# Top-4 weights of 14 of 32 units: copied to their partitions by DMAs from a scratch in HBM instead of products with an expanding tile

## The diff under test

The weights of units 5, 7, ..., 31 (`SENT`, 14 of them) are no longer made by TensorE. Once per launch TensorE transposes the weights `ww` a second time, not split in two parts (8 transposes more), ScalarE copies the two tiles of 64 x 512 to SBUF, and the SP queue stores them in a scratch `w_d` in HBM. For each unit of `SENT` four DMAs then read one row of 512 values each and write it to 32 partitions, into one of four SBUF buffers; VectorE reads this buffer instead of a PSUM bank. The other 18 units (`MADE`) are made as before, and take the three PSUM banks in turn.

```diff
+SENT = tuple(u for u in range(5, 32, 2))
+MADE = tuple(u for u in range(32) if u not in SENT)
...
+        wTf = [hsb[0:64, 0, 0:512], eb[0:64, 0:512]]
+        sent_to = [part_of(L1 + 8, 512 * i, 512) for i in range(4)]
...
+        w_d = nc.dram_tensor("w_d", (2, 64, 512), F32, kind="Internal").ap()
...
+            for i, u in enumerate(SENT):                       # the SP queue
+                b, g = 2 * (u // 4) + u % 2, u % 4 // 2
+                if i < 2:
+                    sp.wait_ge(wTf_copied, i + 1)
+                    sp.dma_start(w_d[i], wTf[i]).then_inc(w_stored, 16)
+                if i == 0:
+                    sp.wait_ge(w_ab_ready, 4)
+                if i < 2:
+                    sp.wait_ge(w_stored, 16 * i + 16)
+                if i >= 4:
+                    sp.wait_ge(weighted, SENT[i - 4] + 1)
+                for m in range(4):
+                    sp.dma_start(sent_to[i % 4][32 * m:32 * m + 32, :],
+                                 w_d[g, 4 * b + m:4 * b + m + 1, :].broadcast_to([32, 512])).then_inc(sent_in[i % 4], 16)
...
             gelu(3, 3)                                         # ScalarE
+            for g in range(2):
+                act.wait_ge(wTf_out, g + 1)
+                copy(wTf[g], ps[0:64, g, :], wTf_copied)
             with act.Fori(4, UNITS, 4) as u:
...
                 dve.wait_ge(gelu_done, u + 1)                  # VectorE
-                dve.wait_ge(spread_out, u + 1)
+                if u in SENT:
+                    k = SENT.index(u)
+                    dve.wait_ge(sent_in[k % 4], 64 * (k // 4) + 64)
+                    made = sent_to[k % 4]
+                else:
+                    k = MADE.index(u)
+                    dve.wait_ge(spread_out, k + 1)
+                    made = ps[:, SPREAD[k % 3], :]
                 b = hg[:, 512 * d:512 * d + 512]
-                V.tensor_tensor(b, b, ps[:, SPREAD[u % 3], :], ALU.mult).then_inc(weighted, 1)
+                V.tensor_tensor(b, b, made, ALU.mult).then_inc(weighted, 1)
...
             def spread_weights(u):                             # TensorE
-                wait(pe, weighted, u - 2)
+                k = MADE.index(u)
+                if k >= 3:
+                    pe.wait_ge(weighted, MADE[k - 3] + 1)
                 b, g = unit(u)
-                mm(ps[:, SPREAD[u % 3], :], expand[:, b * P:(b + 1) * P], wTs[:, 512 * g:512 * g + 512],
+                mm(ps[:, SPREAD[k % 3], :], expand[:, b * P:(b + 1) * P], wTs[:, 512 * g:512 * g + 512],
                    start=True, stop=True).then_inc(spread_out, 1)
...
                 ins.then_inc(wT_out, 1)
+                pe.wait_ge(gelu_done, g + 1)
+                for s in range(4):
+                    at = 256 * g + 64 * s
+                    ins = nc.tensor.transpose(ps[0:64, g, s * P:(s + 1) * P], ww[:, at:at + 64], ident[:])
+                ins.then_inc(wTf_out, 1)
...
                 for v in (u + 3, u + 4):
-                    if v < UNITS:
+                    if v in MADE:
                         spread_weights(v)
                 for v in (u, u + 1):
                     project(v, last=v >= UNITS - 4)
+                if u == 0:
+                    pe.wait_ge(wTf_copied, 2)
```

More of the change, by code:

```diff
@@ L306, in build @@
         spread_out = sem("spread_out")
+        wTf_out = sem("wTf_out")
+        wTf_copied = sem("wTf_copied")
+        w_stored = sem("w_stored")
+        w_d = nc.dram_tensor("w_d", (2, 64, 512), F32, kind="Internal").ap()
+        sent_in = [sem(f"sent_in{i}") for i in range(4)]
         weighted = sem("weighted")
```

## What the kernel has to compute

```python
def _ssinf3(x, P, C, W1, b1, W2, b2, G1, g1b, G2, g2b):   # S, R, M, K = 8, 16, 64, 4; H = 32
    z = jnp.einsum('nd,sdr->nsr', xf, P)
    scores = jnp.einsum('nsr,smr->nsm', z, C)
    topv, topi = jax.lax.top_k(scores, K)
    w = jax.nn.softmax(topv, axis=-1)
    ...
    h = jax.nn.gelu(jnp.einsum('nsr,nskrh->nskh', z, W1g) + b1g)
    yl = jnp.einsum('nskh,nskhr->nskr', h, W2g) + b2g
    comb = jnp.einsum('nskr,nsk->nsr', yl, w)
    ...
    out = jax.nn.gelu(comb @ G1 + g1b) @ G2 + g2b
```

## Where the time went without the edit

| quantity | value |
|---|---|
| time, median of 3 (lowest to highest) | 639.46 us (639.08 to 639.89) |
| time of the profiled execution, and its span | 640.0 us, span 638.2 us |
| busy over the span | PE 618.0 us (97%), PEld 520.5, DVE 534.1, ACT 426.3, POOL 7.6 |
| DMA | 201.20 MB, mean 315 GB/s |
| window 615 to 620 us: busy | PE 5.00 of 5.00 us, DVE 3.58, ACT 2.81, granted PE clock 1.00, DMA share 0.00 |

### Profiler output for the unedited kernel

How to read it: one execution, slowest core, us unless ns; L and a number is a source line. 1 busy time by engine, 2 the same in 40 slices (tenths; PEclk the granted TensorE clock), 3 DMA queues, 4 the chain that set the end, 5 groups by cost and what they waited for, 6 DMA issues and landing times.

```text
span 638.2 us, 9289 instructions
## 1 busy us (share of the span) xinstructions
PE 618.0 (97%) x3493; PEld 520.5 (82%) x3493; DVE 534.1 (84%) x513; ACT 426.3 (67%) x423; POOL 7.6 (1%) x17
## 2 busy tenths in 40 slices
PE   7899999999999999999999999999999999999997
PEld 4678888887878888888888888888888887986664
DVE  5998999998889988888888888888888885585774
ACT  5776888888567677677777677667767760451463
POOL 1000000000000000000000000000000000000000
PEclk9999999999999999999999999999999999999899
DMA  8996999997769999999999999999999993673000
GB/s 322 415 427 252 400 372 380 368 387 292 289 248 338 380 356 370 376 361 365 347 380 356 360 373 358 366 364 354 370 359 379 341 383 154 223 263 153 1 3 26
DMA packets 22786, 201.20 MB, mean 315 GB/s; under 512 B 2790, under 2 KB 3430, under 8 KB 8171
## 3 DMA queue, kind: packets, MB, share of 16 engines
q1 hardware_dynamic: 22762, 200.89, 81.2%
HBM read 200.48 MB, written 0.39 MB: 315 GB/s over the span
## 4 chain that ended last, share of the span: by engine, by line
PE 77%; DVE 10%; ACT 6%; DMA 3%; issue 2%; SPq 1%; POOL 0%; DVEq 0%; ACTq 0%
PE ps L1306 20%; PE ps L1308 20%; PE ps L1307 20%; DVE wlo L801 4%; ACT whi L464 3%; PE ps L1631 3%; DMA raw<-stream_d 3%; PE ps L1564 2%; PE ps L1738 2%; PE ps L1746 1%; PE ps L1755 1%; PE ps L1370 1%; DVE wlo L869 1%; DVE yb L996 1%; ACT whi L470 1%
## 5 line engine op out<-in xcount | busy, mean ns | idle before, releaser
L801 DVE TENSOR_TENSOR wlo<-raw,whi 128x3072 fp32r<-128x3072 f32 (+3 forms) x103 | 333.5, 3239 | 43.1 <-ACT whi L464 42.3
L464 ACT ACTIVATE whi<-raw 128x3072 fp32r<-128x3072 f32 (+2 forms) x104 | 279.4, 2687 | 59.2 <-PE ps L1308 59.2
L1306 PE MATMUL ps<-whi,xTh 128*128 128x512 f32 (+2 forms) x470 | 184.1, 392 | 4.1 <-DVE wlo L869 1.7
L1307 PE MATMUL ps<-wlo,xTh 128*128 128x512 f32 (+2 forms) x470 | 178.0, 379 | 0.0
L1308 PE MATMUL ps<-whi,xTl 128*128 128x512 f32 (+2 forms) x470 | 177.9, 379 | 0.0
L1306 PEld LDWEIGHTS ps<-whi,xTh 128*128 128x128 f32 x470 | 88.3, 188 | 23.8 <-DVE wlo L869 2.6
L1308 PEld LDWEIGHTS ps<-whi,xTl 128*128 128x128 f32 x470 | 88.1, 187 | 18.1
L1307 PEld LDWEIGHTS ps<-wlo,xTh 128*128 128x128 f32 x470 | 88.4, 188 | 15.7
L1306 PE MATMUL ps<-whi,oTh 128*128 128x384 f32 x290 | 99.2, 342 | 1.7 <-DVE oTl L1002 1.4
L1308 PE MATMUL ps<-whi,oTl 128*128 128x384 f32 x290 | 97.4, 336 | 0.0
L1307 PE MATMUL ps<-wlo,oTh 128*128 128x384 f32 x290 | 97.4, 336 | 0.0
(11 more groups left out here) (283 smaller groups left out, 529.5 us busy)
## 6 DMA issues: line engine op xcount, KB each, us to landing
raw<-stream_d SPq DMA_DIRECT2D x111, 1536.0 KB, 8.4
raw<-stream_d SPq DMA_DIRECT2D x16, 768.0 KB, 13.6
raw<-stream_d SPq DMA_DIRECT2D x3, 512.0 KB, 6.4
hTs<-rows_d SPq DMA_DIRECT2D x4, 384.0 KB, 10.4
gqm<-rows_d SPq DMA_DIRECT2D x4, 384.0 KB, 10.9
raw<-stream_d SPq DMA_DIRECT2D x1, 1472.5 KB, 6.5
raw<-stream_d SPq DMA_DIRECT2D x1, 1280.0 KB, 6.6
pa<-rows_d SPq DMA_DIRECT2D x3, 384.0 KB, 11.8
```

Source lines behind the costliest of these rows:

```text
L464: nc.scalar.activation(whi[:, k % S, 0:n], raw[:, k % R, 0:n], ACT.Copy).then_inc(hi_ready, 1)
L801: V.tensor_tensor(wlo[:, k % S, 0:n], raw[:, k % R, 0:n], whi[:, k % S, 0:n].bitcast(F32), ALU.subtract).then_inc(lo_ready, 1)
L1306: mm(out, sh, wh, start=first, stop=False, skip_group_check=shared)
L1307: mm(out, sh, wl, start=False, stop=False, skip_group_check=shared)
```

## On the chip

New time over old: 1.0111, so slower.

The changed kernel takes 646.24 us (median of 4 runs, 645.83 to 648.30) where the kernel before takes 639.67 us in the same session. It is 6.6 us slower by the medians; the ratio on record, which is taken over all runs, is 1.0111, with a 95% interval of 1.0088 to 1.0133. The profiled execution took 648.3 us, with a span of 646.3 us, so its trace shows 8.1 us more than the span of 638.2 us before.

A forecast was written before the change was run, and what follows sets the result against it. The prediction took TensorE to bound the unit loop. From 639.46 us it took off 4.1 us for saved spreads and added 0.9 for transposes and 1.3 for the stall, giving 637.6 us, range 635.6 to 641.5.

The forecast's parts named there:

- issuing loads four sent units ahead is enough: In the unit loop: later loads, issued four sent units ahead, nearly 6 us, have their landing covered.
- The stall at the start: Start of the loop: the second store queues behind the first loads and unit 7 depends on it, 1.3 us of stall.
- The gain on TensorE: Unit loop: one spread fewer in 14 pairs, a pair 1.50 us in place of 1.79, saving 4.1 us.
- The eight transposes: Before the first spread, on TensorE's path: eight more transposes cost 0.9 us.
- the clock behind the loop: TensorE's clock in the tail after the loop: the prediction has no term for it.
- The way to slower: Unit loop waits for DMA if small packets or repeated rows bring 256 KB to 2.1 us: about 645.9 us; slower 0.25.

## Looking back

### Why the prediction was wrong

The forecast was 637.6 us, with 635.6 to 641.5 as range; the measured time is 646.24 us.

- **The step that failed: that issuing loads four sent units ahead is enough.** The forecast priced a load by its time to landing (about 2 us, measured 2.0 us), which being ahead was to cover, and gave the issue no price. The SP queue issues one DMA in 0.42 us plus 0.04 us between two. Four loads for each of 14 units are 56 x 0.46 = 26 us of issuing at the least, and 30 us with the second store's round trip, one issue of 1.5 us and short waits for VectorE; the whole loop took 28 us before and was to take 24. A unit's four issues take 1.86 us, more than TensorE's 1.46 us a pair, so the queue falls behind unit by unit. This is the main cause of the slowdown. With half the bytes in the same 56 loads the kernel took 646.12 us, the same. With the two stores issued first it took 643.7 us with 56 loads (the kernel before 639.6 us in that session), and 641.4 us with 28 loads that carry the same bytes (639.0 us before); with the stores first and the loads of ten of the 14 units left out it took 638.0 us (639.0 us before).
- **The number could have been read beforehand.** The trace of the kernel before shows the SP queue taking about as long over two DMAs of 384 KB (start us, us):

```profile
58.71 0.33 SPq L369 DMA_DIRECT2D hTs<-rows_d  x1
59.08 0.43 SPq L369 DMA_DIRECT2D gqm<-rows_d  x1
```

  Other issues at the start of that launch take from 0.24 to 1.60 us each.

- **The stall at the start was mis-sized: 1.3 us forecast, 5.5 us measured.** The changed kernel waits 1.6 us for unit 5 and 3.9 us for unit 7. The second store did queue behind the first loads, as was argued, and the forecast had the order right; its price was off. The transfer was not slowed by them, for it landed in 2.24 us, like the first in 2.29. It was late because four loads are issued before it (1.77 us), which themselves wait for the first store, and because four more issues and a landing of 3.3 us follow it. With both stores issued first the kernel took 643.7 us, 2.5 us less than the changed kernel.
- **The gain on TensorE was right.** Forecast were 1.46 us a pair with one spread left, taken as 1.50; where no load holds it up, in the runs with 28 loads or with 16, the chain shows 1.46 to 1.47 us, against 1.79 before. Nothing is wrong with the saving of about 0.33 us a pair. In the changed kernel it is hidden because the weights arrive more slowly than that: from unit 7 to unit 31 the changed kernel needs 23.1 us for 12 pairs, 1.93 us each.
- **The eight transposes were mis-sized the other way.** 0.9 us were put in. From the first transpose to the first spread the chain takes 1.7 us (600.02 to 601.71) in place of 1.3 us (600.41 to 601.72), so 0.4 us.
- **A term that was put at nothing: the clock behind the loop.** After the waits for the last weights TensorE's granted clock is 0.50 from 638 to 641 us, and its last two stages take 2.08 and 3.19 us in place of 1.16 and 2.86. That is 1.25 of the 8.1 us between the two traces. With the stores first and 28 or 16 loads the same stages took 1.16 and 2.86 us again.
- **The way to slower had the right time by luck, for the wrong reason.** It gave 645.9 us if the bytes held up the loop, since packets are small and rows repeated. Outside the short pauses told below the loads run at 138 to 148 GB/s with about half of the DMA engines' time in use, which is the rate of the issuing: 64 KB every 0.46 us are 142 GB/s. Half the bytes gave the same time, and the same bytes in the same 2 KB packets, but in half as many DMAs, gave 641.4 us.

### What to carry to other kernels

Price a DMA three times: its issue on the queue (0.46 us here for 32, 64 and 128 KB alike, one after the other), its transfer, and its landing; for the 56 small DMAs of this loop the first was the bound. Count the DMAs of a loop, multiply, and compare with the loop before moving work to them; if the count is too high, put more into each DMA, but keep a dimension that spreads over all 16 engines outermost (32 rows did here, 4 did not). A round trip through HBM at the head of a loop is paid as latency, so issue all stores before the first wait, which gave 2.5 us here. Sharing the issuing between the queues of two engines was not run.

### What the runs showed of the hardware that had not been expected

- **One DMA in place of four was slower.** One DMA of 256 KB per unit, with a slowest dimension of 4, ran at 102 GB/s on a quarter of the DMA engines, and the kernel took 658.6 us; four DMAs of 64 KB each, with 32 rows outermost, came to 148 GB/s and 646.2 us.
- **TensorE's clock was lower after two of the waits for weights.** In the changed kernel TensorE is idle from 610.6 to 614.1 us; its granted clock is then 0.50 from 614 to 617 us (the lower of its two levels, 1.2 GHz of 2.4), 0.77 on average in the first window below, and the four matmuls for the hidden values take 1.15 us in the chain in place of 0.67. After the waits for the last weights the tail runs at 0.78 and 0.90. A wait in between did nothing of the kind: TensorE is idle for 1.8 us before 628.45 us, and the clock stays at 1.00 up to 637 us.

```profile
615.00:620.00 5.00, 5.00 (x63) 3.23 (x62) 3.30 (x6) 2.85 (x6) 0.00 (x0) 0.77 0.48 138
...
635.00:640.00 5.00, 3.15 (x33) 2.30 (x34) 1.52 (x3) 1.31 (x4) 0.00 (x0) 0.78 0.09 27
640.00:646.00 6.00, 3.34 (x9) 1.59 (x8) 1.11 (x2) 0.37 (x1) 0.00 (x0) 0.90 0.18 66
```

  The 1.25 us that the last two stages of TensorE lose there are nearly all of the 1.3 us that the tail grew in this trace.
- **Twice in the loop nearly all transfers pause for about 0.8 us.** Windows of the changed kernel:

```profile
612.00:612.80 0.80, 0.00 (x0) 0.00 (x0) 0.00 (x0) 0.00 (x0) 0.00 (x0) 1.00 0.07 15
626.40:627.20 0.80, 0.22 (x8) 0.00 (x0) 0.00 (x0) 0.61 (x2) 0.00 (x0) 1.00 0.09 15
```

  The loads under way land after 3.3 and 3.6 us instead of 2.0. Single issues of such loads that take 1.5 to 1.8 us appear too, in every run but the two with 14 loads. What causes either was not tried and stays open.
